# A transformer layer with self-attention, cross-attention and mixture of experts: a new gate, a second GELU bank, query stacks by one identity product, and a new bank plan

**Profile.** How to read it: one execution, slowest core, us unless ns; L and a number is a source line. 1 busy time by engine, 2 the same in 40 slices (tenths; PEclk the granted TensorE clock), 3 DMA queues, 4 the chain that set the end, 5 groups by cost and what they waited for, 6 DMA issues and landing times.

```text
span 885.5 us, 9314 instructions
## 1 busy us (share of the span) xinstructions
PE 791.1 (89%) x3541; PEld 403.3 (46%) x3549; DVE 428.3 (48%) x1021; ACT 358.9 (41%) x494; POOL 109.4 (12%) x84
## 2 busy tenths in 40 slices
...
DMA packets 18213, 19.94 MB, mean 23 GB/s; under 512 B 1730, under 2 KB 11224, under 8 KB 18168
## 3 DMA queue, kind: packets, MB, share of 16 engines
...
## 4 chain that ended last, share of the span: by engine, by line
PE 77%; DVE 9%; issue 6%; POOL 4%; ACT 2%; SPq 0%; DMA 0%; POOLq 0%; DVEq 0%; ACTq 0%
PE banks L1026 13%; PE banks L1037 11%; PE banks L1015 8%; PE banks L1377 7%; PE banks L1345 5%; PE banks L1367 3%; DVE nm L936 2%; POOL gt L450 2%; PE banks L1328 2%; PE banks L1275 2%; PE banks L1244 2%; PE banks L1273 2%; PE banks L1247 2%; PE banks L1292 1%; PE banks L1286 1%
## 5 line engine op out<-in xcount | busy, mean ns | idle before, releaser
L504 ACT ACTIVATE hT<-banks,cols 128x512 f32<-128x512 f32 x128 | 87.9, 687 | 243.4 <-PE banks L1026 243.2
L936 DVE TENSOR_REDUCE nm<-banks 128x1 fp32r<-128x512 f32 x256 | 161.3, 685 | 32.4 <-PE banks L1345 31.2
L1026 PE MATMUL banks<-x1T,w 128*128 128x512 f32 x256 | 144.8, 648 | 2.4 <-ACT hT L504 2.4
L1037 PE MATMUL banks<-hT,w 128*128 128x512 f32 x256 | 134.9, 611 | 11.0 <-DVE ys L692 11.0
L635 ACT ACTIVATE px<-banks 128x1024 f32<-128x1024 f32 x128 | 125.5, 1023 | 45.3 <-PE banks L1367 44.9
L1015 PE MATMUL banks<-sel_r,eye_r 128*128 128x512 f32 x304 | 101.6, 433 | 1.0 <-ACT px L635 0.9
L692 DVE TENSOR_TENSOR ys<-banks,combB 128x512 f32<-128x512 f32 x32 | 22.1, 690 | 149.5 <-PE banks L1037 149.5
L1037 PEld LDWEIGHTS banks<-hT,w 128*128 128x128 f32 x256 | 47.7, 194 | 78.3 <-issue 51.5
L417 POOL TENSOR_TENSOR rstd<-ve,misc 128x4 f32<-128x4 f32 x20 | 20.3, 1016 | 452.0 <-DVE ve L673 452.0
L1026 PEld LDWEIGHTS banks<-x1T,w 128*128 128x128 f32 x256 | 41.8, 196 | 66.1 <-ACT hT L504 58.4
L1377 PE MATMUL banks<-px,vf 128*32 128x512 f32 x512 | 69.1, 612 | 1.4 <-ACT px L635 0.7
...
## 6 DMA issues: line engine op xcount, KB each, us to landing
...
```

The lines of the kernel that those rows point to most:

```text
L504: act.activation(hT[:, j % 2, :], bank[H_BANK], ACT.Gelu, bias=cols[:, ROW_B1 + j:ROW_B1 + j + 1]).then_inc(k["h_act"], 1)
L936: dve.tensor_reduce(nm[:, t, g, BLK * hh:BLK * hh + 1], bank[s1_bank(g, t, hh)], AX.X, ALU.max, negate=True).then_inc(k["f_max"], 1)
L1026: pe.matmul(bank[H_BANK], w1[:, e, c * P:(c + 1) * P], x1T[:, p % 2, :], start=True, stop=True).then_inc(k["h_ready"], 1)
L1037: pe.matmul(bank[Y_BANK], w2[:, FC * e + c, :], hT[:, j % 2, :], start=(c == 0), stop=(c == FC - 1)).then_inc(k["y_part"], 1)
```

**Timings so far.**

| | us |
|---|---|
| runs shown (3) | median 888.74, 887.21 to 889.29 |
| profiled execution, its own time | 887.32 |
| its span | 885.5 |
| PE busy | 791.1 (89%) |
| PE weight loads | 403.3 (46%) |
| DVE busy | 428.3 (48%) |
| ACT busy | 358.9 (41%) |
| POOL busy | 109.4 (12%) |
| mean granted TensorE clock | 0.961 of full |

**Reference program.**

```python
x = x + attn(_layernorm(x))        # one head of 128, causal
x = x + xattn(_layernorm(x), ctx)  # 16 heads of 8, keys from 154 context rows, masked
x = x + ffn(_layernorm(x))
# ffn(x): 16 heads of 8 with rotary q and k, then a top-2 mixture of 8 experts
x1 = layernorm(x + attention(x) @ Wo + bo) * g1 + be1
gate_probs = softmax(x1 @ Wg + bg)
topk_p, topk_i = top_k(gate_probs, 2)
topk_p = topk_p / sum(topk_p)
comb = sum(one_hot(topk_i) * topk_p)
h = gelu(einsum('bsd,edf->bsef', x1, W1) + b1)   # 8 experts, 512 wide
y = einsum('bsef,efd->bsed', h, W2) + b2
return layernorm(x1 + einsum('bse,bsed->bsd', comb, y)) * g2 + be2
```

**Patch.** The gate compares the logits themselves. Two maxima are found first; POOL then raises e to their difference, one number a row (128x4 in place of 128x32), and the two weights are 1 / (1 + e^d) and e^d / (1 + e^d). The power is issued in step 8 and read in step 12; the steps are spread over the units in a new pattern, and in the last gate the first eight come ahead of the moments and rows of the previous batch's end. On POOL the power comes ahead of that batch's rstd there.

GELU inputs of chunks 4 and on alternate between banks 6 and 5, and from chunk 5 on an up waits for the GELU of the chunk two back. For this the other tiles leave bank 5 in the tail and the w gaps: heads turned in banks 4 and 3, two ahead of and two behind `a_sums` in place of three and one; key stacks in banks 1 and 2, queries projected in bank 0, stacks in banks 3 to 7.

In w3 the scale comes ahead of the rows. q2 is one product of the identity with the stacked queries in place of two selection products, in both attentions. The last group's cross sums go to bank 0. `end_rows` of batches 0 to 2 waits for POOL's addition of the last expert, too, and leaves out the products of ys; the last batch keeps them. The filler ahead of s2 is left out in the last group of batches 0 to 2. In the self-attention the wait for the scaled expert moves from t = 1 to t = 2 and the first s2 waits for one more stack copy.

Core of the diff (indentation cut; left out are lines that only change a bank's number, among them those of `qhi`, `hatT`, `onT`, `f_proj` and `keep_warm`):

```diff
@@ -105,7 +105,8 @@
- H_BANK, Y_BANK = 6, 7
+ H_BANKS, Y_BANK = (6, 5), 7
+ SINGLE_BANK = 4
@@ -115,7 +116,7 @@
- ST_BANKS = (4, 5, 6, 7, 4, 5, 6, 7)
+ ST_BANKS = (3, 4, 5, 6, 7, 4, 5, 6)
@@ -147,6 +148,11 @@
+ def h_bank(j):
+     return H_BANKS[0] if j < SINGLE_BANK else H_BANKS[j % 2]
@@ -188,7 +194,7 @@
- euler = sb("euler", [P, T, NE])
+ euler = sb("euler", [P, T])
@@ -307,8 +313,10 @@
- XQ_BANKS = (0, 1, 4, 5)
+ XQ_BANKS = (1, 2, 4, 5)
+ X_SUM_BANKS = (3, 3, 3, 0)
+ X_HEAD_BANKS = (4, 1, 2, 3)
@@ -420,7 +428,7 @@
- if e == NE - 1:
+ if p == B - 1 and e == NE - 1:
@@ -428,7 +436,7 @@
- pool.wait_ge(k["rT_added"], (NE - 1) * p + e)
+ pool.wait_ge(k["rT_added"], NE * p + e)
@@ -447,7 +455,7 @@
- pool.tensor_tensor(gt[:, 1], euler[:], gt[:, 0], ALU.pow).then_inc(k["g_exp"], 1)
+ pool.tensor_tensor(gs[:, 6, :], euler[:], gs[:, 5, :], ALU.pow).then_inc(k["g_exp"], 1)
@@ -483,8 +491,8 @@
+ gate_exp(B - 1)
- gate_exp(B - 1)
@@ -501,7 +509,7 @@
- act.activation(hT[:, j % 2, :], bank[H_BANK], ACT.Gelu,
+ act.activation(hT[:, j % 2, :], bank[h_bank(j)], ACT.Gelu,
@@ -685,10 +693,8 @@
- if e:
-     dve.wait_ge(k["rT_added"], (NE - 1) * p + e)
- elif p:
-     dve.wait_ge(k["r_turned"], p)
+ if p or e:
+     dve.wait_ge(k["rT_added"], NE * p + e)
@@ -732,8 +738,7 @@
- normalise_heads(1, p, 1, 5)
- normalise_heads(2, p, 1, 3)
+ normalise_heads(1, p, 1, 3)
@@ -742,7 +747,8 @@
- normalise_heads(3, p, 1, 4)
+ normalise_heads(2, p, 1, 4)
+ normalise_heads(3, p, 1, 3)
@@ -808,40 +814,40 @@
  if i == 1:
-     own.inc(dve.reduce_max(gs[:, 0, :], flat(2), AX.X))
+     own.inc(dve.reduce_max(gs[:, 1, :], flat(2), AX.X))
  elif i == 2:
-     dve.tensor_tensor(flat(0), flat(2), per_token(0), ALU.subtract).then_inc(k["g_shift"], 1)
+     own.inc(dve.tensor_tensor(flat(3), flat(2), per_token(1), ALU.is_equal))
  elif i == 3:
+     own.inc(dve.tensor_tensor(flat(5), flat(3), rank, ALU.mult))
+ elif i == 4:
+     own.inc(dve.reduce_max(gs[:, 2, :], flat(5), AX.X))
+ elif i == 5:
+     own.inc(dve.tensor_tensor(flat(4), flat(5), per_token(2), ALU.is_equal))
+ elif i == 6:
+     own.inc(dve.scalar_tensor_tensor(flat(8), flat(4), NEG, flat(2), ALU.mult, ALU.add))
+ elif i == 7:
+     own.inc(dve.reduce_max(gs[:, 3, :], flat(8), AX.X))
+ elif i == 8:
+     dve.tensor_tensor(gs[:, 5, :], gs[:, 3, :], gs[:, 1, :], ALU.subtract).then_inc(k["g_shift"], 1)
+     own.inc(dve.tensor_tensor(flat(6), flat(8), per_token(3), ALU.is_equal))
+ elif i == 9:
+     own.inc(dve.tensor_tensor(flat(9), flat(6), rank, ALU.mult))
+ elif i == 10:
+     own.inc(dve.reduce_max(gs[:, 4, :], flat(9), AX.X))
+ elif i == 11:
+     own.inc(dve.tensor_tensor(flat(7), flat(9), per_token(4), ALU.is_equal))
+ elif i == 12:
-     own.inc(dve.reduce_max(gs[:, 1, :], flat(1), AX.X))
- elif i == 4:
-     own.inc(dve.tensor_tensor(flat(3), flat(1), per_token(1), ALU.is_equal))
- elif i == 5:
-     own.inc(dve.tensor_tensor(flat(5), flat(3), rank, ALU.mult))
- elif i == 6:
-     own.inc(dve.reduce_max(gs[:, 2, :], flat(5), AX.X))
- elif i == 7:
-     own.inc(dve.tensor_tensor(flat(4), flat(5), per_token(2), ALU.is_equal))
- elif i == 8:
-     own.inc(dve.scalar_tensor_tensor(flat(8), flat(4), -4.0, flat(1), ALU.mult, ALU.add))
- elif i == 9:
-     own.inc(dve.reduce_max(gs[:, 3, :], flat(8), AX.X))
- elif i == 10:
-     own.inc(dve.tensor_tensor(flat(6), flat(8), per_token(3), ALU.is_equal))
- elif i == 11:
-     own.inc(dve.tensor_tensor(flat(9), flat(6), rank, ALU.mult))
- elif i == 12:
-     own.inc(dve.reduce_max(gs[:, 4, :], flat(9), AX.X))
+     own.inc(dve.tensor_scalar(gs[:, 0, :], gs[:, 6, :], 1.0, None, ALU.add))
  elif i == 13:
-     own.inc(dve.tensor_tensor(flat(7), flat(9), per_token(4), ALU.is_equal))
+     own.inc(dve.reciprocal(gs[:, 7, :], gs[:, 0, :]))
  elif i == 14:
-     own.inc(dve.tensor_tensor(flat(2), flat(4), flat(7), ALU.add))
-     own.inc(dve.tensor_tensor(gs[:, 5, :], gs[:, 1, :], gs[:, 3, :], ALU.add))
+     own.inc(dve.tensor_tensor(gs[:, 8, :], gs[:, 6, :], gs[:, 7, :], ALU.mult))
+     own.inc(dve.tensor_tensor(flat(0), flat(4), per_token(7), ALU.mult))
  elif i == 15:
-     own.inc(dve.tensor_tensor(flat(3), flat(2), flat(1), ALU.mult))
-     own.inc(dve.reciprocal(gs[:, 6, :], gs[:, 5, :]))
+     own.inc(dve.tensor_tensor(flat(1), flat(7), per_token(8), ALU.mult))
  else:
-     dve.tensor_tensor(comb[:], flat(3), per_token(6), ALU.mult).then_inc(k["g_comb"], 1)
+     dve.tensor_tensor(comb[:], flat(0), flat(1), ALU.add).then_inc(k["g_comb"], 1)
@@ -855,7 +861,7 @@
- GATE_STEPS = ((1, 2), (3,), (4,), (5, 6), (7,), (8, 9), (10,), (11, 12), (13, 14), (15, 16))
+ GATE_STEPS = ((1,), (2, 3), (4, 5), (6,), (7, 8), (9, 10), (11,), (12, 13), (14,), (15, 16))
@@ -892,30 +898,30 @@
-     dve.tensor_copy(ot[:, g, :], bank[3]).then_inc(k["x_ot"], 1)
+     dve.tensor_copy(ot[:, g, :], bank[X_SUM_BANKS[g]]).then_inc(k["x_ot"], 1)
-     normalise_heads(t, n, 0, (4, 5, 0, 1)[t])
+     normalise_heads(t, n, 0, X_HEAD_BANKS[t])
+ scale_experts(p, "w3")
  ln_rows(2, n, x2, hat3, k["ln_hat2"])
- scale_experts(p, "w3")
@@ -988,11 +994,11 @@
- gate_step(B - 1, 1)
- gate_step(B - 1, 2)
+ for i in range(1, 9):
+     gate_step(B - 1, i)
- for i in range(3, 17):
+ for i in range(9, 17):
@@ -1017,13 +1023,13 @@
-     pe.wait_ge(k["h_act"], NJ * p + j)
+     pe.wait_ge(k["h_act"], NJ * p + (j if j <= SINGLE_BANK else j - 1))
- pe.matmul(bank[H_BANK], w1[:, e, c * P:(c + 1) * P], x1T[:, p % 2, :], start=True,
+ pe.matmul(bank[h_bank(j)], w1[:, e, c * P:(c + 1) * P], x1T[:, p % 2, :], start=True,
@@ -1133,15 +1139,16 @@
+ pe.wait_ge(k["a_done"], n + 1)
+ pe.wait_ge(k["mT_ready"], 2 * (n + 1))
-     dst = bank[4 + g // 2][:, (g % 2) * KC:(g % 2 + 1) * KC]
+     dst = bank[1 + g // 2][:, (g % 2) * KC:(g % 2 + 1) * KC]
- pe.wait_ge(k["x_v"], (1 + HG) * (n + 1))
@@ -1163,17 +1170,27 @@
- pe.wait_ge(k["y_scaled"], NE * (p + 1))
- for t in range(T):
-     pe.matmul(bank[Y_BANK][:, t * P:(t + 1) * P], combT[:, t * P:(t + 1) * P], b2[:], start=(t == 0),
-               stop=False, skip_group_check=True)
- for t in range(T):
-     pe.matmul(bank[Y_BANK][:, t * P:(t + 1) * P], ys[:, t * P:(t + 1) * P], eye[:], start=False,
-               stop=False, skip_group_check=True)
- pe.wait_ge(k["rT_added"], (NE - 1) * (p + 1))
- for t in range(T):
-     ins = pe.matmul(bank[Y_BANK][:, t * P:(t + 1) * P], rT[:, t * P:(t + 1) * P], eye[:], start=False,
-                     stop=True, skip_group_check=True)
+ tokens = lambda t: slice(t * P, (t + 1) * P)
+ if p < B - 1:
+     pe.wait_ge(k["rT_added"], NE * (p + 1))
+     for t in range(T):
+         pe.matmul(bank[Y_BANK][:, tokens(t)], rT[:, tokens(t)], eye[:], start=(t == 0),
+                   stop=False, skip_group_check=True)
+     for t in range(T):
+         ins = pe.matmul(bank[Y_BANK][:, tokens(t)], combT[:, tokens(t)], b2[:], start=False,
+                         stop=True, skip_group_check=True)
+ else:
+     pe.wait_ge(k["y_scaled"], NE * (p + 1))
+     for t in range(T):
+         pe.matmul(bank[Y_BANK][:, tokens(t)], combT[:, tokens(t)], b2[:], start=(t == 0),
+                   stop=False, skip_group_check=True)
+     for t in range(T):
+         pe.matmul(bank[Y_BANK][:, tokens(t)], ys[:, tokens(t)], eye[:], start=False,
+                   stop=False, skip_group_check=True)
+     pe.wait_ge(k["rT_added"], NE * (p + 1) - 1)
+     for t in range(T):
+         ins = pe.matmul(bank[Y_BANK][:, tokens(t)], rT[:, tokens(t)], eye[:], start=False,
+                         stop=True, skip_group_check=True)
@@ -1188,17 +1205,18 @@
- turn_heads(1, 5)
- turn_heads(2, 3)
+ turn_heads(1, 3)
- turn_heads(3, 4)
+ turn_heads(2, 4)
+ pe.wait_ge(k["on_ready"], T * (2 * p + 1) + 2)
+ turn_heads(3, 3)
- pe.wait_ge(k["on_ready"], T * (2 * p + 1) + 2)
- turn_normalised(p, 1, 5)
+ pe.wait_ge(k["on_ready"], T * (2 * p + 1) + 3)
+ turn_normalised(p, 1, 4)
@@ -1253,9 +1271,7 @@
- dst = bank[XQ2_BANKS[g]]
- pe.matmul(dst, sel_r[:, 0, g, :], qhi[:], start=True, stop=False, skip_group_check=True)
- pe.matmul(dst, sel_r[:, 1, g, :], qlo[:], start=False, stop=False, skip_group_check=True)
+ pe.matmul(bank[XQ2_BANKS[g]], eye_r[:], qst[:, g, :], start=True, stop=False, skip_group_check=True)
@@ -1267,12 +1283,13 @@
- if g:
+ acc = bank[X_SUM_BANKS[g]]
+ if 0 < g < G - 1:
-     pe.matmul(bank[3][blk(hh), :], vx[:, HG * g + hh, :], px[:, g % 2, hh, :], start=True,
+     pe.matmul(acc[blk(hh), :], vx[:, HG * g + hh, :], px[:, g % 2, hh, :], start=True,
- pe.matmul(bank[3], vxt[:, g, :], pxt[:, g % 2, :], start=False, stop=True,
+ pe.matmul(acc, vxt[:, g, :], pxt[:, g % 2, :], start=False, stop=True,
@@ -1305,18 +1322,18 @@
- turn_heads(t, (4, 5, 0, 1)[t])
+ turn_heads(t, X_HEAD_BANKS[t])
@@ -1349,8 +1366,7 @@
- pe.matmul(dst, sel_r[:, 0, g, :], qhi[:], start=True, stop=False, skip_group_check=True)
- pe.matmul(dst, sel_r[:, 1, g, :], qlo[:], start=False, stop=False, skip_group_check=True)
```

(8 more changed lines are left out.)

40 lines of the change are left out of this document (20 added, 20 removed).

**Forecast.** The prediction took PE's chain (77%) to bound the kernel, with its waits on other engines. Gains summing to 66.9 us took 887.32 to 820.4 us, forecast as 821.8 us at the median; range 811 to 838 us.

**Outcome.**

| | kernel before | changed kernel |
|---|---|---|
| median of the executions | 889.01 us | 838.46 us |
| lowest to highest | 887.21 to 889.38 us | 833.08 to 847.39 us |
| profiled execution, its time and span | 887.32 us, 885.5 us | 838.8 us, 837.0 us |
| PE busy | 89% of the span | 93% |
| chain that ended last | PE 77%, issue 6%, POOL 4% | PE 81%, issue 3%, POOL 1% |

A forecast was written before the change was run, and what follows sets the result against it.

The forecast's parts named there:

- A: Rival: in the unit stage PE's small waits bring the clock down, about 4 us a batch, 834 us; chance 0.11.
- B: Rival: the second bank for GELU inputs buys nothing, ups stay 1.91 us apart, 835 us; chance 0.10.
- D: Rival: the gate's power still ends last at unit 7, 2 to 4 us a batch return, 830 us; chance 0.04.
- Gate in the cross attention: Cross attention units of batches 1 to 3: the smaller power is hidden and DVE's idle time goes, 18.5 us.
- w3: Gap w3 of batches 1 to 3: the scale ahead of the rows ends PE's wait and half clock, 15.4 us.
- Two banks: Last feed-forward, gaps and tails: ups no longer wait for the GELU just before, 13.0 us.
- The extra wait ahead of the first score product: Start of self-attention: waiting for group 3's query copy costs 0.3 us, hidden; 1.3 us in all without cover.
- q2 in self-attention: Self-attention loop: dropping the second selection product saves 0.24 us each time it is on the path, 3.2 us.
- No fillers in the last group: Last group of self-attention, batches 0 to 2: leaving out fillers saves 0.9 us a batch, 2.7 us.
- The last gate: PE's 13.55 us wait in the last part: idle time behind the power and slow DVE steps go, 5.3 us.
- end_rows: Tails: POOL's expert addition replaces ys transposes, 1.1 us won in two tails, 0.3 us lost in the last.
- C: Rival: the clock falls in self-attention's last group without fillers and stays low into the tail, slower; chance 0.02.

The follow-up runs named there:

- e4: Changed kernel with two 128x512 fillers in each self-attention q2, ahead of the wait for the last maximum; median 830.71 us.
- e9: Kernel before with the new gate alone, including its earlier steps in the last part; median 868.3 us, ratio 0.9771.
- e10: Kernel before with only w3's scale issued ahead of the four normalised rows; median 875.53 us, ratio 0.9852.
- e8: e4 with one bank for GELU's inputs again, each up behind the GELU of the one before; 842.02 us.
- e7: e4 with group 3's stacks in banks 6 and 7, the first score product waiting only for group 2's copies; 831.01 us.
- e2: Changed kernel with two selection products again for q2, in self-attention only; median 830.43 us.
- e12: Kernel before with self-attention's q2 by one product and all fillers kept; median 895.87 us, ratio 1.0045.
- e3: Changed kernel with the fillers of self-attention's last group put back in batches 0 to 2; median 831.57 us.
- e5: Kernel before with only self-attention's q2 by one product and no last-group fillers in batches 0 to 2; median 896.08 us, ratio 1.0034.
- e11: e4 with all sixteen last-gate steps before batch 2's rows are normalised, batch 2's output store moved and short fillers; median 820.15 us, ratio 0.9239.
- e1: Changed kernel once more, no edit; six executions from 832.34 to 851.45 us.
- e6: e4 with 5 fillers ahead of the last tail's end_rows and 38 ahead of the last comb transposes; five executions, 826.77 to 832.35 us.

**Why the prediction was right and where it was not.**

That the result comes out at the upper end of the stated range is luck. The end at 838 us was drawn for the rivals A, B and D (834, 835 and 830 us), and none of them came as described. The forecast's own sum missed by 17 us. Between the two profiles it had 66.9 us and 48.5 were measured; of the 18.4 us that are missing, the loops of batches 0 to 2 lack 8.3, the last part 5.6 and the beginnings of self-attention 2.0. So the mechanisms of most terms were right, and one step had no price in the sum at all: the clock in the self-attention loop.

The working against the stretches of e4, whose loops are undisturbed (each stretch from one marked PE product to the next, kernel before minus e4, all batches summed):

| stretch | forecast | measured |
|---|---|---|
| units, with the cross q2 | 22.3 | 22.8 |
| to self-attention's projections (w3, last sums, w2, w4) | 20.9 | 19.7 |
| w5, w6 | 1.4 | 1.7 |
| first score product to values | 0 | -2.0 |
| loops of batches 0 to 2 (q2, last fillers) | 5.1 | 4.5 |
| tails ahead of batches 2 and 3 | 6.0 | 5.2 |
| last values to the end (q2, tail, gate, feed-forward) | 11.2 | 4.7 |
| ahead of batch 0's units | 0 | -1.2 |
| sum | 66.9 | 55.4 |

The fillers of e4, 0.7 us a batch, are in its loops; without them 6.6 us were won there, for the forecast 5.1, and 1.4 of these are a short fall of the kernel before in batch 1.

*Gate in the cross attention.* Right, in mechanism and size: no idle time left behind the power, and e9 gives 19.0 us for 18.5. That DVE is the bound behind the stall even at half clock also holds: in the changed kernel a window at 392 us has 0.55 with DVE busy 2.96 us of 3.

```profile
392.00:395.00 3.00, 3.00 (x10) 1.58 (x10) 2.96 (x7) 0.57 (x1) 2.92 (x3) 0.55 0.00 0
```

*w3.* Right; 14.1 us for 15.4, the difference being mostly five products that take 4.58 us, not 4.3 (e10).

*Two banks.* Right in mechanism, 11.3 us at the medians or 9.6 by the stretches for 13.0 (e8). The term that was too big is the last feed-forward: its scales come every 7.06 us in e4, before every 7.61, and from the first scale to the last it is 3.7 us less, not 4.6. The sum had one place an expert where a product starts 0.1 us late; the timeline has two. (27 x 0.19 us is also 5.1 and not 5.2 us.)

*The extra wait ahead of the first score product.* Wrong. It was costed at 0.3 us and hidden behind ACT's table; it costs 0.5 us four times. In batch 1 the stacks' last product starts at 294.17 us and the filler behind it at 294.78, behind the copy of qst, where the kernel before goes on at once. The sum gave the price without cover as 1.3 us in all; measured is 2.0. e7 shows that this wait is the cause, and that taking it away wins a third of it.

*q2 in self-attention.* This is the step that failed. The size was right: from one q2 to the next it is 12.31 us, not 12.55, and e2, with the second product back, has loops 0.7 us longer than the undisturbed ones. What it was set against was wrong: the sum took the loop to be the same loop, 0.24 us shorter. It is a loop in which the clock falls. By e12 the edit that was to give 3.2 us costs 7.1 us at the median; and in the changed kernel the falls make the difference to e4: 830.7 us against 838.46 and 844.25 in two sets of executions. The kernel before had a small sign of it. In its profile, batch 1, the same sums behind the q2 of the last group take 1.84 us:

```profile
343.28 0.47 PE L1352 MATMUL banks<-qhi,sel_r 128*128 128x512 f32 x1 [0.61 <-DVE nm L936]
...
344.73 1.84 PE L1377 MATMUL banks<-px,vf 128*32 128x512 f32 x8
```

It was over by 349 us and cost 1.4 us (52.85 us for the loop, 51.45 in batch 2), and so I read past it. A loop whose clock falls once in four passes before the change was the place to ask what happens with less work in it. That a fall can last 24 us and cost 8.7 that trace doesn't show: the long ones begin at the q2 of groups 1 and 2, and no profile with two products has one there.

*No fillers in the last group.* Right in size: 0.9 us a batch in the loops without a fall, e3 against the changed kernel. In the medians of e3, and of e5 against e12, it is lost in the falls.

*The last gate.* Too big: 5.3 us were taken, PE's wait fell by 4.0 and 2.3 us arrived (e9). What was wrong is the reading of the 13.55 us as a wait for the power. Most of it was the order of DVE's work: the gate's steps stand behind the row statistics of batch 2, and these wait for end_rows. e11 takes that order away, and comb comes 9.0 us sooner behind an end_rows that hasn't moved. Then the half clock behind the wait: from comb's transposes to the first scale 13.0 us in the changed kernel, before 11.2, since the wait now ends while the clock is still low, and five products pay for it.

*end_rows.* In the middle tails the forecast is about right, 5.2 us for 6.0 with the GELU part. In the last tail the sum has 0.3 us lost where the profile has 1.33 us of waiting for POOL.

The rivals. A came true in part: in the changed kernel and e1 the clock falls in the unit stage of batches 2 and 3, for some 3 to 7 us, and the price is nothing or 0.6 us (batch 2 of e1 has 19.96 us from the first unit to the cross q2, where the changed kernel has 19.38), not 4. The Trainium skill, "TensorE: Matmul & The Clock Gate", section "A second HAM failure mode: psum-queue depth-cycling", says of another kernel that frequent short idle times make the clock swing; it thus named the right kind of trouble, and I put it in the wrong stage. The traces agree with it in part. All falls in the loops begin behind a wait for a maximum ahead of q2, and where fillers fill that wait (e4, e6, e7, e8, e11) none of 20 self-attentions in the profiles has a fall. But the waits are the same where the clock holds: ahead of the four q2 of a batch 0.14 to 0.16, 0.19 or 0.20, 0.19 or 0.20 and 0.60 to 0.62 us, in the kernel before and in the changed one. The kernel before, group 2 of batch 1, against the [0.19 <-DVE nm L942] ahead of the long fall above:

```profile
330.73 0.47 PE L1352 MATMUL banks<-qhi,sel_r 128*128 128x512 f32 x1 [0.19 <-DVE nm L936]
331.03 0.40 PE L1353 MATMUL banks<-qlo,sel_r 128*128 128x512 f32 x1
```

So the wait alone doesn't explain it; what differs there is the second product behind it. B is out (e8), D too (no DVE wait for POOL among the units). C, slower because the loop's own products hold the clock, named the wrong products and the wrong place, but was the only rival that put a price on a loop at half clock. On the kernel before, its sign is right: e5 and e12 are slower.

What stays open: why the fall comes at that q2 in one execution and not in the next, and what ends it after 10, 24 or 31 us. The busy times ahead of it don't differ (e12). Whether it is the missing product, or the place in time that everything behind it takes, couldn't be told apart, since e2 and e4 change both; nor was the one product tried against another of equal length, so that the identity product itself, and not the missing one, matters is not ruled out; in e2, where the old product is back, one execution in five still has the lower clock.
